# Moving the mask of negative entries from VectorE to GpSimd in the first phase of a graph-attention kernel

**Profile.** The page is one execution under the profiler, slowest core; times in us unless marked ns, Lnnn a source line. Parts: engine busy times, 40 slices in busy tenths (PEclk is TensorE's granted clock), DMA queues, the critical chain, the costliest instruction groups (busy, mean ns, idle before and its releaser), DMA issues.

```text
span 1387.5 us, 10708 instructions
## 1 busy us (share of the span) xinstructions
PE 1186.2 (85%) x3144; PEld 482.2 (35%) x3144; DVE 1135.5 (82%) x1355; ACT 1080.1 (78%) x1623; POOL 81.6 (6%) x77
## 2 busy tenths in 40 slices
PE   6899999999970378888898798889788887889996
PEld 3333333333320133334333233333333333344443
DVE  1126767877888999999999999998999899897673
ACT  2347678878977899988988889887897889886760
POOL 0000000000010000100010000001000030020010
PEclk8899999999985699999999999999999999999999
DMA  9567778887873335344353344334343444324310
GB/s 283 177 204 248 263 245 283 268 267 271 274 255 124 127 147 189 122 172 150 129 194 106 131 173 159 126 140 167 127 148 141 152 141 154 115 84 147 110 54 8
DMA packets 73761, 235.01 MB, mean 169 GB/s; under 512 B 12208, under 2 KB 21808, under 8 KB 67680
## 3 DMA queue, kind: packets, MB, share of 16 engines
q1 hardware_dynamic: 73696, 234.28, 48.5%
HBM read 229.86 MB, written 4.39 MB: 169 GB/s over the span
## 4 chain that ended last, share of the span: by engine, by line
PE 41%; ACT 25%; DVE 18%; issue 13%; DMA 1%; SPq 0%; DVEq 0%; POOLq 0%; POOL 0%; ACTq 0%
PE ps_all L618 17%; ACT weights L534 16%; PE ps_all L692 12%; ACT logits L514 8%; DVE products L963 8%; DVE logits L859 6%; PE ps_all L628 5%; PE ps_all L643 2%; PE ps_all L716 1%; DVE holes L844 1%; PE ps_all L645 1%; PE ps_all L702 1%; DVE heads L986 1%; ACT shift L512 1%; PE ps_all L659 0%
## 5 line engine op out<-in xcount | busy, mean ns | idle before, releaser
L692 PE MATMUL ps_all<-products,x_sb 128*128 128x512 f32 x1536 | 712.2, 616 | 164.8 <-DVE products L963 164.0
L534 ACT ACTIVATE weights<-neg_max_bc,e_col 128x512 f32<-128x512 f32 x768 | 485.9, 708 | 18.2 <-DVE products L963 16.2
L963 DVE TENSOR_TENSOR products<-weights,chunks 128x1536 f32<-128x1536 f32 x256 | 446.6, 1765 | 63.7 <-ACT weights L534 41.4
L692 PEld LDWEIGHTS ps_all<-products,x_sb 128*128 128x128 f32 x1536 | 290.6, 195 | 576.9 <-issue 384.6
L514 ACT ACTIVATE logits<-logits,shift 128x2048 f32<-128x2048 f32 (+1 forms) x159 | 310.8, 1954 | 5.2
L859 DVE CUSTOM_DVE_ANT_0 logits<-holes,neg_e_bc,neg_max 128x2048 f32<-128x2048 bf16 (+2 forms) x147 | 280.3, 1915 | 10.7 <-issue 9.1
L618 PE MATMUL ps_all<-chunks,x_sb 128*128 128x512 f32 x512 | 259.9, 631 | 5.3 <-DMA row_pick_sb<-in_row_pick 5.3
L859 DVE CUSTOM_DVE_ANT_0 logits<-holes,neg_e_bc 128x2048 f32<-128x2048 bf16 (+2 forms) x96 | 174.6, 1824 | 14.7 <-DMA neg_e_bc<-neg_e 13.6
L478 ACT ACTIVATE masks<-chunks 128x1024 bf16<-128x1024 f32 x128 | 129.8, 1044 | 59.8 <-PE ps_all L628 31.4
L618 PEld LDWEIGHTS ps_all<-chunks,x_sb 128*128 128x128 f32 x512 | 90.5, 195 | 126.7 <-issue 126.5
L788 DVE TENSOR_SCALAR masks<-masks 128x1024 bf16<-128x1024 bf16 x128 | 54.5, 432 | 76.1 <-ACT masks L478 76.0
(11 more groups left out here) (95 smaller groups left out, 456.9 us busy)
## 6 DMA issues: line engine op xcount, KB each, us to landing
chunks<-in_adj_t SPq DMA_DIRECT2D x256, 512.0 KB, 3.4
row_sb<-in_adj SPq DMA_DIRECT2D x47, 1024.0 KB, 5.6
row_sb<-in_adj SPq DMA_DIRECT2D x22, 512.0 KB, 4.8
neg_e_bc<-neg_e SPq DMA_DIRECT2D x8, 768.0 KB, 8.1
neg_max_bc<-stats SPq DMA_DIRECT2D x8, 768.0 KB, 4.7
scale_bc<-stats SPq DMA_DIRECT2D x8, 768.0 KB, 4.9
row_sb<-in_adj SPq DMA_DIRECT2D x6, 768.0 KB, 4.4
x_sb<-in_x SPq DMA_DIRECT2D x4, 512.0 KB, 8.5
```

The source lines that it names most:

```text
L534: return nc.scalar.activation(weight, neg_max_bc[:, g % 2, k, :], ACT.Sigmoid, bias=e_col[:, column:column + 1])
L692: last = nc.tensor.matmul(ps_u[g % 2][k], x_sb[:, s, :], products[:, c % SETS, k, :], start=(s == 0), stop=(s == TILES - 1))
L963: nc.vector.tensor_tensor(own, weights[:, c % SETS, :, :], slot.unsqueeze(1).broadcast_to([P, HEADS, W]), ALU.mult)\
```

**Starting point.**

- time, median of 3: 1388.37 us (1388.2 to 1390.24)
- the profiled execution: its own time, its span: 1389.27 us, 1387.5 us
- PE busy: 1186.2 us (85%)
- DVE (VectorE) busy: 1135.5 us (82%)
- ACT (ScalarE) busy: 1080.1 us (78%)
- POOL (GpSimd) busy: 81.6 us (6%)
- L788, DVE, the lower masks: 128 of 432 ns, 54.5 us
- L478, ACT, the signs: 128 of 1044 ns, 129.8 us
- L618 and L628, PE, the matmuls of phase one: 259.9 us and 80.4 us

**Task.**

```python
def _gat_head(h, node_adj, edge_adj, W, a):
    hW = h @ W
    hp = (node_adj > 0).astype(hW.dtype) @ hW
    hm = (node_adj < 0).astype(hW.dtype) @ hW
    e_plus = leaky_relu(concatenate([hp, hm], axis=1) @ a, 0.2)[:, 0]
    e_minus = leaky_relu(concatenate([hm, hp], axis=1) @ a, 0.2)[:, 0]
    att = where(edge_adj > 0, e_plus[None, :], NEG_INF)
    att = where(edge_adj < 0, e_minus[None, :], att)
    att = softmax(att, axis=1)
    return att * edge_adj @ hW

node_adj_norm = node_adj with its diagonal set to zero    # the same for edge_adj
node_support = node_adj_norm @ h
edge_output = gru_cell(node_support, h, ...)
edge_support = mean of three _gat_head
node_output = gru_cell(edge_support, h, ...)
out = layernorm(x + de[:, None] * edge_output + dn[:, None] * node_output)
```

**Change tried.** The lower masks are issued on GpSimd; on VectorE the 128 instructions and their waits are left out. The input, the output, the two semaphores and the order of the masks are the same. GpSimd cleans the diagonal of chunk n + 3 before it makes the lower mask of chunk n.

```diff
--- before.py
+++ after.py
@@ -451,14 +451,23 @@
                         ins = nc.gpsimd.tensor_tensor(own, own, keep_sb[:, :], ALU.mult)
                     ins.then_inc(chunk_clean, 1)
 
+                def lower_mask(n):
+                    pool.wait_ge(signs_ready, n + 1)
+                    nc.gpsimd.tensor_scalar(masks[:, n % MASKS, 1, :, :], masks[:, n % MASKS, 0, :, :], 0.0, None, ALU.is_lt)\
+                      .then_inc(masks_ready, 1)
+
                 def root(g):
                     pool.wait_ge(var_ready, g + 1)
                     nc.gpsimd.tensor_tensor(rstd[:, :], var_eps[:, :], minus_half[:, :].broadcast_to([P, GTILES]), ALU.pow)\
                       .then_inc(rstd_ready, 1)
 
-                for n in range(A_SLOTS):
+                for n in range(3):
                     if holds_diagonal(n):
                         clean(n)
+                for n in range(A_SLOTS):
+                    if n + 3 < A_SLOTS and holds_diagonal(n + 3):
+                        clean(n + 3)
+                    lower_mask(n)
                 for g in range(GROUPS + 1):
                     first = A_SLOTS + g * PAIRS + 2 * g
                     if 0 < g and 4 * g > 18:
@@ -782,11 +791,6 @@
                             link(nc.vector.tensor_tensor(u_rest[:, part, :], u_rest[:, part, :], own, ALU.subtract))
                         else:
                             ins.then_inc(u_split, 1)
-
-                def lower_mask(n):
-                    dve.wait_ge(signs_ready, n + 1)
-                    nc.vector.tensor_scalar(masks[:, n % MASKS, 1, :, :], masks[:, n % MASKS, 0, :, :], 0.0, None, ALU.is_lt)\
-                      .then_inc(masks_ready, 1)
 
                 def finish(g, q):
                     if q == 3:
@@ -1029,8 +1033,6 @@
                 def slot_work(slot, negative):
                     if slot % (PAIRS // STARTS) == 0 and slot < PAIRS:
                         split_u(slot // (PAIRS // STARTS))
-                    if slot < A_SLOTS:
-                        lower_mask(slot)
                     if not negative:
                         for p, at in enumerate(SHIFT_SLOT):
                             if at == slot:
```

**After the run.** Slower: a run takes 3.5% more time than it did.

The changed kernel takes 1438.77 us (median; 1433.49 to 1439.32), the kernel before beside it 1389.06 us (1388.2 to 1390.24). The ratio is 1.0349 with a 95% interval of 1.0323 to 1.0375: 50 us slower. The profiled execution is the shortest of its four, 1433.49 us; its span is 1431.7 us, against 1387.5 us before, so the trace shows 44 us of the loss.

A forecast was written before the change was run, and what follows sets the result against it. TensorE was taken to bound the kernel where the change acts. A loss of 20 us from exclusion and late masks, less 2 us gained, gave 18 us slower, 1406 us, in a range of 1385 to 1465 us.

The forecast's parts named there:

- TensorE bounds phase one: Phase one: TensorE is busy 50.00 of 50 us, so the 54.5 us leaving VectorE is hardly on the path.
- The small gain behind phase one: VectorE-bound stretch behind phase one: a smaller backlog of rows handed over could gain 1 to 3 us.
- The price of the compare: Phase one, GpSimd's added instruction of 1024 columns: 1.4 us plus 0.1, an estimate of 1.5 us.
- That GpSimd and VectorE hold each other up: Phase one: the two seem to delay each other; a mask beside a clean took 0.68 instead of 0.43 us.
- How much they exclude each other: Phase one slot: 1.47 + 1.5 = 2.97 us, 0.5 us over TensorE's; 50 us over some 100 slots, half escaping.
- TensorE waiting for single late masks: Phase one: TensorE now and then waits for a mask 1 to 2 us later, included in the 20 us loss.
- The strongest way to the other side: Phase one: compare of about 1.1 us hides, VectorE's 3 us backlog goes, 1385 us; chance of over 0.2% faster 0.14.

**Why the direction held and the size was too small.**

The prediction was 18 us slower; measured were 50 us. The main cause is the time of the moved instruction: a compare of 128 x 1024 bf16 takes GpSimd 2.756 us at its shortest and 3.069 us on average, where VectorE took 0.43 us. At the shortest, 128 compares are 353 us, and with 21 us of cleaning 374 us, of the 383 us between the first compare's start at 14.7 us and the last mask matmuls of the kernel before at 398 us. The rate alone thus uses up the phase and leaves 9 us. The second part is that GpSimd's compares and VectorE's row instructions hold each other up: the compares took 37 us beyond their shortest time, of which 26 us went when the row instructions were reduced to one input. So GpSimd had 389.8 + 21.2 = 411 us to do. It became the serial stage of phase one: compares are 47.3% of the chain of waits over the first 460 us, and phase one ends 47 us later. A smaller part is idle time of GpSimd, 13 us for signs and 9 us for loads between its first and last compare.

Point by point:

- TensorE bounds phase one, so taking 54.5 us from VectorE gains almost nothing: right. TensorE was busy 50.00 of 50 us before. The small gain behind phase one that the prediction allowed for, 1 to 3 us, cannot be told apart: that part lasted 989 us before, 987 us in the changed kernel and 987 to 992 us in the six other kernels that were profiled.
- The price of the compare: this is the step that failed. It was scaled from GpSimd's multiplication that cleans the diagonal, 2.7 ns a column with two inputs, and then halved, since a compare has one input, to 1.5 us. The halving had no row behind it. At the full 2.7 ns the estimate would have been 1024 x 2.7 + 100 = 2.9 us; measured were 2.76 us. The compare on half the columns took 1.479 us, so its rate is 2.5 ns a column: on GpSimd this one-input instruction runs nearly at the rate that the cleaning suggested for two inputs. That the load on GpSimd matters: with only every second mask on GpSimd the kernel took 1405.01 us, 34 us less than with all of them; that lowers the contention too. The Trainium skill, GPSIMD Engine Reference, section Engine selection, calls one-input elementwise work on GpSimd roughly line-rate; the traces do not agree for this compare, with 2.756 us for 1024 columns.
- That GpSimd and VectorE hold each other up: right in kind. With VectorE's rows of phase one reduced to one input, the change cost 25.4 us instead of 50 us, and 96 compares that nothing in phase one waited for slowed the kernel before by 29 us. The Trainium skill, SBUF — State Buffer, section Who interferes with whom, says that a VectorE instruction with two SBUF inputs contends with a GpSimd instruction that reads SBUF; the row instructions agree, at 1501 ns beside the compares with two inputs (1278 ns without them), and at 1214 ns with one input (1213 ns without them).
- How much they exclude each other: the sum assumed that VectorE's 1.47 us and GpSimd's time of a slot (one chunk's turn) may not overlap, and took half of the result. This term was wrong as well. From 250 to 300 us GpSimd made 16 compares, which at their shortest are 44 of the 50 us, while VectorE was busy for 39.09 us, so the two overlap for most of the time. A slot was not 1.47 + 2.76 = 4.2 us long; GpSimd's share came to 411 / 128 = 3.2 us. With the measured 2.76 us the same sum would have given (4.23 - 2.45) x 100 / 2 - 2 = 87 us, far too much: the compare was priced too low and the exclusion too high, and the two errors partly cancelled.
- TensorE waiting for single late masks: not a cause of the full change's loss. With six mask buffers instead of four the kernel took 1435.32 us, about as with four. With GpSimd making half of each mask, in 1.5 us at best, it took 1403.06 us, as with every second mask (1405.01 us); there a part of the loss may still be late masks, since TensorE waited for them.
- What the prediction did not look at: in GpSimd's order the cleaning of chunk n + 3 stands ahead of the mask of chunk n, so the mask waits for the load of a later chunk. In the changed kernel four such loads are on the chain of waits with 17.5 us, in the kernel before none. How much they cost was not tested.
- The strongest way to the other side, a compare of 1.1 us that hides in the ring of four mask buffers: it needed less than half of the time that was measured, 2.756 us.

What stays open is how the 25 us that the change costs when VectorE's rows have one input divide into GpSimd's bare rate, the contention that is left and the loads that a cleaning waits for (28.3 us of the chain there). The same holds with half of the columns on GpSimd, where its rate is no limit and 16 to 17 us were still lost: contention, single late masks and such loads (13 to 14 us of the chain) are all in those traces. The parts do not add up either: three quarters of the compares beside VectorE's own masks cost 29 us, more than half of the columns did, and the likely reason is that VectorE there has both the masks and the waits. A kernel without any VectorE work in phase one was not tried.

**What to carry to other kernels.**

Price an instruction for GpSimd from the rate per column that GpSimd shows in the same trace, with no discount for fewer inputs, and compare the whole of its work with the length of the stage before the question whether it hides in a buffer ring. Here it was 374 us at the shortest times against 383 us, which leaves no room for contention; with it, it was 411 us. Look also at what the engine waits for ahead of the new work: in program order a wait for a later load holds up everything behind it. Work that leaves a busy VectorE for GpSimd does not leave it free: count what VectorE's instructions of two inputs, and the short ones right behind them, lose beside it. If GpSimd must take a share, a part of the columns is far cheaper than all, but here even half of them cost over 1%.

**What the runs showed of the hardware.**

VectorE is not held up for the whole of a GpSimd instruction. Against compares of 2.76 us, VectorE's mask of 1024 columns rose from 405 to at most 1287 ns, a `row_shift` of 3 columns from a median of 162 ns before to at most 1022 ns, a row instruction of 1024 columns from 1.29 to 2.05 us: 0.8 to 0.9 us each. Against compares of 512 columns VectorE's half mask rose from 272 to at most 710 ns, 0.44 us, half as much. So at these two sizes the hold goes with the columns of the compare and is about a third of its duration. The other way, GpSimd's longest compare in the changed kernel is 5077 ns, 2.3 us over the shortest, and a row instruction of 2048 columns lasts 2.28 us. One such instruction is not the limit, though: with every second mask on GpSimd a compare took 6166 ns, 3.4 us over the shortest, while VectorE ran several instructions. The Trainium skill, SBUF — State Buffer, section Who interferes with whom, describes the pair of ports that the two engines share as taken for the whole instruction; for VectorE's row instructions against GpSimd the 2.3 us agree with that, while for GpSimd's compares against VectorE the measured hold is shorter.

The smallest instructions suffer most in proportion: `row_shift`, with one input of 3 columns, had a median of 162 ns before and 875 ns in the changed kernel. It runs right behind the row instructions. With those reduced to one input and all masks still on GpSimd its median was 174 ns (at most 1028 ns), so what delays it so regularly is its place behind an instruction of two inputs. ScalarE's sums of exponentials of the narrow rows wait for it, 20.5 us before and 24.6 us after.
